# A state-space mixer on one core: convolution read from PSUM, decay rows broadcast by DMAs that ScalarE issues

**Profiler page.** How to read it: one execution, slowest core, us unless ns; L and a number is a source line. 1 busy time by engine, 2 the same in 40 slices (tenths; PEclk the granted TensorE clock), 3 DMA queues, 4 the chain that set the end, 5 groups by cost and what they waited for, 6 DMA issues and landing times.

```text
span 1869.1 us, 33087 instructions
## 1 busy us (share of the span) xinstructions
PE 1765.4 (94%) x10240; PEld 1449.8 (78%) x10240; DVE 1492.8 (80%) x2309; ACT 1211.4 (65%) x2607; POOL 1070.4 (57%) x657
## 2 busy tenths in 40 slices
PE   6789999999999999999999999999999998999988
PEld 6578777877788777887788777787778877788767
DVE  7678986789849987589876998588984988758984
ACT  3268773788637785488836776378764787458771
POOL 3237872477616774177733877157851677427873
PEclk9999999999999999999999999999999999999999
DMA  3321100200110000101002001010101001011003
GB/s 108 123 73 29 28 25 10 74 29 29 29 56 30 30 24 22 68 24 29 25 15 74 29 24 28 30 56 29 30 22 63 29 24 30 16 69 29 28 20 123
DMA packets 45083, 76.28 MB, mean 41 GB/s; under 512 B 16736, under 2 KB 18784, under 8 KB 43744
## 3 DMA queue, kind: packets, MB, share of 16 engines
q1 hardware_dynamic: 44896, 73.97, 12.4%
HBM read 67.14 MB, written 6.82 MB: 40 GB/s over the span
## 4 chain that ended last, share of the span: by engine, by line
PE 38%; issue 21%; POOL 19%; DVE 11%; ACT 6%; POOLq 0%; DMA 0%; DVEq 0%; ACTq 0%; SPq 0%
PE ps L796 15%; PE ps L768 15%; DVE acc L1101 7%; POOL wl L664 5%; POOL sqa L694 4%; POOL xdl L670 4%; POOL lm L678 3%; PE ps L844 2%; ACT lm L962 2%; POOL gT L685 2%; PE ps L831 1%; ACT zb L954 1%; DVE prev L1159 1%; PE ps L822 1%; DVE gT_r L1194 1%
## 5 line engine op out<-in xcount | busy, mean ns | idle before, releaser
L768 PE MATMUL ps<-xnT_hi,wh 128*128 128x512 f32 x1152 | 477.6, 415 | 26.4 <-issue 14.3
L768 PE MATMUL ps<-xnT_hi,wl 128*128 128x512 f32 x1152 | 454.6, 395 | 0.0
L768 PE MATMUL ps<-xnT_lo,wh 128*128 128x512 f32 x1152 | 453.7, 394 | 0.0
L1101 DVE SCALAR_TENSOR_TENSOR acc<-raw,cpar,acc 128x1024 f32<-128x1024 f32 x216 | 384.5, 1780 | 51.5 <-ACT acc L944 46.4
L962 ACT ACTIVATE lm<-ps,sTg 128x128 f32<-128x128 f32 x1024 | 290.9, 374 | 111.9 <-PE ps L831 110.5
L685 POOL TENSOR_TENSOR gT<-y,zb 128x512 f32<-128x512 f32 x128 | 242.7, 1896 | 178.9 <-DVE y L1182 178.9
L664 POOL TENSOR_TENSOR wl<-wraw,wh 128x512 fp32r<-128x512 f32 x144 | 251.5, 1746 | 154.5 <-ACT wh L935 154.5
L949 ACT ACTIVATE th<-acc 128x1024 f32<-128x1024 f32 x80 | 84.8, 1060 | 320.6 <-DVE acc L1101 320.6
L670 POOL TENSOR_TENSOR xdl<-xdt,sTg 128x512 f32<-128x512 f32 x128 | 137.2, 1072 | 257.9 <-DVE xdt L1140 257.9
L768 PEld LDWEIGHTS ps<-xnT_hi,wh 128*128 128x128 f32 x1152 | 218.9, 190 | 82.9 <-issue 30.2
L768 PEld LDWEIGHTS ps<-xnT_hi,wl 128*128 128x128 f32 x1152 | 218.7, 190 | 50.4
(11 more groups left out here) (219 smaller groups left out, 3325.2 us busy)
## 6 DMA issues: line engine op xcount, KB each, us to landing
wraw<-wt_in SPq DMA_DIRECT2D x147, 256.0 KB, 2.6
ow<-owt_in SPq DMA_DIRECT2D x8, 2048.0 KB, 7.4
xin<-x_in SPq DMA_DIRECT2D x8, 256.0 KB, 5.1
ffn_factor<-ff SPq DMA_DIRECT2D x8, 256.0 KB, 4.6
xc<-ffn_factor SPq DMA_DIRECT2D x8, 256.0 KB, 2.9
xc<-x_in SPq DMA_DIRECT2D x8, 256.0 KB, 3.0
out<-th SPq DMA_DIRECT2D x8, 256.0 KB, 2.0
token_scalars<-sT SPq DMA_DIRECT2D x1, 1536.0 KB, 5.7
```

The source lines that it names most:

```text
L768: mm = pe.matmul(bank(h), wt[:, n % 3, k * P:(k + 1) * P], xt[:, k, sl(h)], start=i == 0, stop=i == 3 * KT - 1)
L1101: did(dve.scalar_tensor_tensor(acc[:, :], raw[:, K - 1 - k:K - 1 - k + L], par[:, K - 1 - k:K - k], acc[:, :], ALU.mult, ALU.add), conv)
```

**Old kernel.**

- time, median of 3 runs: 1865.74 us (1864.17 to 1869.4)
- the profiled execution's own time: 1870.84 us
- its span: 1869.1 us
- granted clock of TensorE, mean: 0.988
- busy: TensorE, VectorE: 1765.4 us (94%), 1492.8 us (80%)
- busy: ScalarE, GpSimd: 1211.4 us (65%), 1070.4 us (57%)
- busy in 250 to 480 us: TensorE, VectorE, ScalarE, GpSimd: 221.38, 186.14, 157.50, 137.23 us of 230
- moved by DMA: 76.28 MB, mean 41 GB/s

**Task.**

```python
xn = layernorm(x)
proj = xn @ in_proj_w.T                    # gate 8192, x 8192, B 1024, C 1024, dt 128
xBC = silu(causal_conv(xBC, conv_w, K=4) + conv_b)      # depthwise, along the tokens
dt = softplus(dt + dt_bias);  cum = cumsum(dt * A) within chunks
scores = (C_i . B_j) * exp(cum_i - cum_j) * (j <= i) * dt_j
y = scores @ x  +  (C * exp(cum)) @ carried_state  +  D * x
g = y * silu(gate)
g = g * rsqrt(mean(g*g over the group) + eps) * norm_w
out = x + (g @ out_w.T) * silu(ffn(xn))
```

**Modification.** The copies to `raw` are gone: the x tile stays in PSUM, and each tap is read from there, shifted, over the two banks. Even tiles are projected into banks 0 and 1, odd tiles into banks 4 and 5. The row-spreading matmuls are gone, and with them `cg`, `one_head` and the split of cum. In their place a DMA reads two rows of cum from DRAM and writes them to all partitions of `cb`; SyncE issues the two of a group's first turn, ScalarE those of the later ones, in its own order. The sums of squares move to bank 7.

```diff
         def project(g, n, h):
-                if n == 0 or (n >= 4 and n % 2 == 0):
-                    need(pe, z_done, g, n - 4 + h + 1 if n else h - 1)
+                if n == 1:
+                    need(pe, z_done, g, h - 1)
+                elif n == 2:
+                    need(pe, conv, g, 3)
+                elif n == 3:
+                    need(pe, conv, g, 6)
+                elif n % 2 == 0:
+                    need(pe, conv, g, 3 * (1 + n // 2))
                 else:
-                    t = {1: 0, 2: 1}.get(n, 2 + (n - 3) // 2)
-                    need(pe, tap_out, g, 2 * t + h + 1)
+                    need(pe, z_done, g, n - 5 + h + 1)
...
-                        mm = pe.matmul(bank(h), wt[:, n % 3, k * P:(k + 1) * P], xt[:, k, sl(h)],
+                        mm = pe.matmul(bank(proj_bank(n, h)), wt[:, n % 3, k * P:(k + 1) * P], xt[:, k, sl(h)],
...
+        def proj_bank(n, h):
+            return 4 * (n % 2) + h
+        def proj_banks(n):
+            return ps[:, proj_bank(n, 0):proj_bank(n, 0) + 2, :].rearrange("p b t -> p (b t)")
+        def load_cum(eng, g, p, h):
+            eng.dma_start(cb[:, :, sl(h)], d["cum"][bass.ds(g * GH + 2 * p, 2), sl(h)].unsqueeze(0)
+                          .broadcast_to([P, 2, HALF])).then_inc(cum_in[h][0], 16)
...
         SyncE, group:
-                for s in range(2):
-                    sp.dma_start(cg[s * GH:(s + 1) * GH, :].bitcast(F32), d["hl"][s, bass.ds(g * GH, GH), :])\
-                        .then_inc(sc_in[0], 16)
+                for h in range(2):
+                    need(sp, decay, g, -2 + 2 * h)
+                    load_cum(sp, g, 0, h)
...
         TensorE:
-            def spread_(g, p, h, a):
-                need(pe, e_done, g, 4 * p + 2 * h + a - 1)
...
-                did(pe.matmul(bank(spread_bank(a)), one_head[:, 2 * p + a:2 * p + a + 1].broadcast_to([P, P]),
-                              cg[:, sl(h)], start=True, stop=True), spread)
...
         ScalarE, take:
-                did(act.copy(raw[:, K - 1 + h * HALF:K - 1 + (h + 1) * HALF], bank(h)), raw_out)
-                did(act.activation(acc[:, sl(h)], bank(h), ACT.Identity, bias=par[:, K:K + 1],
+                did(act.activation(acc[:, sl(h)], bank(proj_bank(n, h)), ACT.Identity, bias=par[:, K:K + 1],
                                    scale=par[:, K - 1:K]), tap_out)
...
         ScalarE, decays:
-                need(act, spread, g, 4 * p + 2 * h + a + 1)
+                need(act, cum_in[h], g, 16 * (p + 1))
...
-                cum = bank(spread_bank(a))
                 for c in range(CH):
-                    i = act.activation(lm[:, 2 * h + a, chunk(c)], cum[:, chunk(c)], ACT.Relu,
-                                       bias=sT[:, 0, h * CH + c, 2 * p + a:2 * p + a + 1], scale=-1.0)
+                    cc = h * CH + c
+                    i = act.activation(lm[:, 2 * h + a, chunk(c)], cb[:, a, chunk(cc)], ACT.Relu,
+                                       bias=sT[:, 0, cc, 2 * p + a:2 * p + a + 1], scale=-1.0)
...
-                did(act.activation(e2[rows, h, :], cum[rows, :], ACT.Exp), e_done)
+                did(act.activation(e2[rows, h, :], cb[rows, a, sl(h)], ACT.Exp), e_done)
...
         ScalarE, turns of a group:
                     decays(g, p, 1, 0)
+                    if more:
+                        need(act, decay, g, 4 * p + 2)
+                        load_cum(act, g, p + 1, 0)
                     decays(g, p, 1, 1)
...
                     take(g, 3 + p, 4 + 2 * p, 1)
+                    if more:
+                        need(act, decay, g, 4 * p + 4)
+                        load_cum(act, g, p + 1, 1)
...
         VectorE, convolve:
-                    did(dve.scalar_tensor_tensor(acc[:, :], raw[:, K - 1 - k:K - 1 - k + L],
-                                                 par[:, K - 1 - k:K - k], acc[:, :], ALU.mult, ALU.add), conv)
+                    did(dve.scalar_tensor_tensor(acc[:, k:], proj_banks(n)[:, 0:L - k],
+                                                 par[:, K - 1 - k:K - k], acc[:, k:], ALU.mult, ALU.add), conv)
```

More of the change, by code:

```diff
@@ L69, in prologue @@
         v, u, w1, lnw, d1, e0, rr = (sb(n, [P, L]) for n in ("dv", "du", "dw", "dln", "dd", "de", "dr"))
-        dt, cum = sb("dt", [P, L]), sb("cum", [P, L])
+        dt = sb("dt", [P, L])
         place = [c["late"]]
@@ L80, in late @@
             return t
-        chi, clo = late("chi", [P, L], F32R), late("clo", [P, L], F32R)
+        cum = late("cum", [P, L])
         cdec = late("cdecp", [P, NC])
@@ L93, in prologue @@
         sm, rs = sb("sm", [P, NC]), sb("rsm", [P, NC])
-        pick = sb("pick", [P, GH])
         s_x = [sem(f"x_loaded{m}") for m in range(NC)]
@@ L154, in _ @@
                 sp.dma_start(w[0][:, n % 2, :], d["wt"][n]).then_inc(s_aw[n % 2], 16)
[L156 to L160, removed]
+            sp.wait_ge(s_dv, 13)
+            sp.dma_start(d["cum"], cum[:, :]).then_inc(stored, 16)
+            sp.wait_ge(s_da, 5)
             sp.dma_start(d["cdec"].rearrange("c h -> h c"), cdec[:, :], allow_slow_non_contiguous=True).then_inc(stored, 16)
@@ L195, in _ @@
             pool.memset(c["ones"][:, :], 1.0).then_inc(s_const, 1)
-            pool.tensor_tensor(pick[:, :], ident[:, 0:GH], ident[:, GH:2 * GH], ALU.add).then_inc(s_const, 1)
-            pool.wait_ge(s_const, 16)
+            pool.wait_ge(s_const, 15)
             pool.affine_select(out=c["tri"][:, :], in_=c["tri"][:, :], compare_op=ALU.is_ge, fill=0.0, base=0,
                                pattern=[[1, P]], channel_multiplier=-1).then_inc(s_const, 1)
-            pool.tensor_copy(c["one_head"][:, :], pick[:, :]).then_inc(s_const, 1)
         @block.tensor
@@ L266, in T_ @@
                 if f == 0:
-                    pe.wait_ge(s_dv, 16)
-                    pe.wait_ge(s_da, 5)
+                    pe.wait_ge(s_dv, 14)
+                    pe.wait_ge(s_da, 4)
                     pe.wait_ge(s_hw, 2)
@@ L331, in _ @@
             act.wait_ge(s_dv, 13)
-            act.copy(chi[:, :], cum[:, :]).then_inc(s_da, 1)
-            act.wait_ge(s_dv, 16)
+            act.wait_ge(s_dv, 14)
             act.activation(d1[:, :], d1[:, :], ACT.Exp).then_inc(s_da, 1)
@@ L428, in _ @@
             link(dve.tensor_tensor_scan(cum[:, :], reset[:, :], w1[:, :], 0.0, ALU.mult, ALU.add))
-            dve.wait_ge(s_da, 4)
-            link(dve.tensor_tensor(clo[:, :], cum[:, :], chi[:, :], ALU.subtract))
-            link(dve.tensor_tensor(cum[:, :], chi[:, :], clo[:, :], ALU.add))
             cc = cum[:, :].rearrange("p (c t) -> p c t", t=CS)
@@ L482, in mixer @@
         (gT, gT_r), (ow, ow_r) = c["gT"], c["ow"]
-        ident, tri, ones, mhalf, one_head = (c[n] for n in ("ident", "tri", "ones", "mhalf", "one_head"))
+        ident, tri, ones, mhalf = (c[n] for n in ("ident", "tri", "ones", "mhalf"))
         cpar_b, cpar = c["cpar_b"], c["cpar"]
@@ L487, in mixer @@
         cdec = sb("cdecg", [P, NC, GH])
-        cg = sb("cg", [P, L], F32R)
-        raw = sb("raw", [P, K - 1 + L])
+        cb = sb("cb", [P, 2, L])
         acc = sb("acc", [P, L])
@@ L518, in mixer @@
         w_hi, w_lo = sem("w_hi", NT, AHEAD), sem("w_lo", NT, AHEAD)
-        sc_in, dn_in, ow_in = sem("sc_in", 64), sem("dn_in", 16), sem("ow_in", 16)
+        sc_in, dn_in, ow_in = sem("sc_in", 32), sem("dn_in", 16), sem("ow_in", 16)
+        cum_in = [sem(f"cum_in{h}", 16 * NP) for h in range(2)]
         ow_scaled = sem("ow_scaled", NP)
         projected = sem("projected", 2 * NT, 2)
-        raw_out, tap_out = sem("raw_out", 2 * (NP + 2)), sem("tap_out", 2 * (NP + 2))
+        tap_out = sem("tap_out", 2 * (NP + 2))
         conv, tanh_x, x_done = sem("conv", 3 * (NP + 2)), sem("tanh_x", NP + 2), sem("x_done", NP + 2)
@@ L528, in mixer @@
         chunk_states, state_step = sem("chunk_states", 2 * NP), sem("state_step", 13 * NP)
-        spread, lag = sem("spread", 4 * NP), sem("lag", 4 * NP)
-        decay, e_done = sem("decay", 4 * NP), sem("e_done", 4 * NP)
+        lag, decay, e_done = sem("lag", 4 * NP), sem("decay", 4 * NP), sem("e_done", 4 * NP)
         m_done, m_done_pool = sem("m_done", 3 * NP), sem("m_done_pool", NP)
@@ L568, in mixer @@
         OUT_BANKS = (2, 3, 6, 7)
+        VAR_BANK = 7
+        def proj_bank(n, h):
+            return 4 * (n % 2) + h
+        def proj_banks(n):
+            return ps[:, proj_bank(n, 0):proj_bank(n, 0) + 2, :].rearrange("p b t -> p (b t)")
         def ow_high(p):
@@ L592, in g_low @@
             return gT_r[:, p, chunk(m)]
-        def spread_bank(a):
-            return 4 + a
+        def load_cum(eng, g, p, h):
+            eng.dma_start(cb[:, :, sl(h)], d["cum"][bass.ds(g * GH + 2 * p, 2), sl(h)].unsqueeze(0)
+                          .broadcast_to([P, 2, HALF])).then_inc(cum_in[h][0], 16)
         block = ctx.enter_context(nc.Block())
@@ L614, in group @@
                 if first:
-                    sp.wait_ge(const[0], 3)
-                    sp.wait_ge(stored, 16 * (4 + NC))
```

(63 more changed lines are left out.)

**Forecast.** TensorE and VectorE were taken to share the 19.7 us turn, TensorE alone setting about 18.2 us after. Gains of 1.3 to 1.7 us over 64 turns make 83 to 109 us; taking 95 gives 1771 us, 8 in 10 between 1742 and 1820.

**After the run.** Faster: a run takes 6.7% less time than it did.

The kernel takes 1741.88 us (median of 4, 1740.59 to 1745.29), before 1867.57 us on the same chip. The ratio is 0.9332, 95% interval 0.9311 to 0.9353: 6.7% faster.

A forecast was written before the change was run, and what follows sets the result against it.

The forecast's parts named there:

- the split of the sum: Per channel-block turn: 0.8 us matmul work, 0.4 us waiting, 0.1 to 0.5 us TensorE's small waits; together 1.3 to 1.7 us.
- the spreading matmuls: Four row-spreading matmuls a turn on TensorE; removing them was to save 0.8 us of work and 0.4 us of waiting.
- the shorter chain: Chain through ScalarE and VectorE, ending over 2 us earlier; TensorE's small waits on it were to give 0.1 to 0.5 us.
- the chain over VectorE: ScalarE's two evictions, three convolution passes, tanh and silu before the next transposes; VectorE was to get back 1.6 us a turn.
- the exponential: TensorE's wait for the exponential that frees the spreading matmuls' bank: 26.2 us in all, 0.4 us a turn.
- 64 such turns: Turns of the channel-block loop, 19.7 us each, some 1260 us of the span; the gain was multiplied over all 64.
- The pass itself: Convolution pass on VectorE: 1780 ns before, to come near 1.25 us when read from PSUM.
- the pass in the silu: Pass of the same width over two inputs in the silu, 1217 ns, set beside the convolution pass of 1780 ns.
- The added DMAs: Two 512 KB broadcasts a turn, issued by ScalarE about 10 us before use, to land unseen in 3 to 4 us.
- The rival of 1900 us: Broadcasts land late or hold up weight tiles, each turn waiting 2 us longer than it gains; slower was given 0.09.

**Why the forecast had the direction right and the size too small.**

**The main cause.** The gain comes from reading the taps of the convolution from PSUM: VectorE's passes and GpSimd's instructions no longer hold each other up, and TensorE alone sets the turn. With the copies to SBUF and the taps from them put back, and all else as after, the kernel took 1882 us instead of 1742, slower than before the change (ratio 1.0072). The passes carry most of it: passes from SBUF alone gave 1837 us (+96), the copies alone 1774 us (+32).

**Why a pass is shorter.** A pass from the copy has two inputs in SBUF, one from PSUM has one. From SBUF it took 1780 ns in the mean, 1277 at the least and 2210 at the most; from PSUM 1273 to 1285 ns always. The excess follows GpSimd. In the first group of the kernel before, one GpSimd subtraction fell into three passes; this is the timeline of the two engines there:

```profile
89.46 2.16 POOL L664 TENSOR_TENSOR wl<-wraw,wh 128x512 fp32r<-128x512 f32 x1
...
87.88 4.83 DVE L1101 SCALAR_TENSOR_TENSOR acc<-raw,cpar_b,acc 128x1024 f32<-128x1024 f32 x3 [11.42 <-ACT acc L944]
```

The three took 4.83 us instead of 3.92, and the subtraction 2.16 instead of 1.30 us. In a turn, with GpSimd at work all through, they took 5.75 us, and GpSimd's two sums 4.25 instead of 2.53. One by one, in the turn of the kernel before, two sums of GpSimd and the second and third pass of VectorE:

```profile
905.57 2.02 POOL L694 TENSOR_TENSOR sqa<-sqa,sqb 128x512 f32<-128x512 f32 x1 [1.20 <-ACT sqb L975]
...
906.47 2.21 DVE L1101 SCALAR_TENSOR_TENSOR acc<-raw,cpar,acc 128x1024 f32<-128x1024 f32 x1
...
907.56 2.27 POOL L694 TENSOR_TENSOR sqa<-sqa,sqb 128x512 f32<-128x512 f32 x1
...
908.71 2.20 DVE L1101 SCALAR_TENSOR_TENSOR acc<-raw,cpar,acc 128x1024 f32<-128x1024 f32 x1
```

They end at 907.59, 908.68, 909.83 and 910.91 us, each some 1.1 us after the one of the other engine. So the two engines take turns, one instruction at a time, and each instruction's time holds its wait for the other. The Trainium skill, SBUF — State Buffer, "Who interferes with whom", says that a VectorE instruction with two SBUF inputs contends with a GpSimd instruction that reads SBUF, and one with at most one such input doesn't, outside certain modes. The traces agree on both sides: the passes from PSUM are flat, and GpSimd's sums and subtractions beside them are short.

**The step that failed: the split of the sum.** The forecast gave 1.2 us of a turn's gain to the spreading matmuls (0.8 us of work, 0.4 of waiting) and 0.1 to 0.5 us to the shorter chain. It had the end right: TensorE alone sets the turn after the change. But it read the matmuls as what was gained, and the chain over VectorE as a small rest. With the matmuls replaced by DMAs, and taps and banks as before, the kernel took 1883 us against 1869 (ratio 1.0074), so this part of the change bought nothing by itself. Before the change VectorE (17.80 us busy in a turn of 19.69), GpSimd (15.39 us) and the waits between them, ScalarE and TensorE set the turn. Only once the passes were short did TensorE's work count: four matmuls put back into each turn of the kernel after cost 43 us (1785 us), not the 51 (64 x 0.8) that the forecast gave them.

**The size.** Forecast was a turn of 18.2 us after, measured 17.72: 1.97 us less than before, not 1.5. TensorE's idle time of 0.78 us went, where the forecast had 0.4 us for the exponential and 0.1 to 0.5 for the rest; its busy time fell by 1.19 us, where the forecast had 0.8. It counted 64 such turns, but the last of a group convolves nothing, and the first steps of a group gain less; the 56 steps inside the groups gave 101 us together. That this comes near the forecast's 95 us is luck: too little gain a turn, times too many turns. The 31 us that were missing lie mostly where it took nothing: 15 us over the last turns and the heads, and 9 us before the first turn. With the passes alone put back to SBUF, the stretches over last turns and heads took 591 us again (589 before, 574 after), and the first xdt stayed at 109.9 us. So the 15 us come from the passes as well, and the 9 us don't; which part of the shorter prologue gave them was not tested.

**The pass itself** was sized rightly, 1.25 us forecast and 1.28 measured, against 1.78, but the forecast gave no reason why one from PSUM should be shorter. It took its size from the pass in the silu, which also has two SBUF inputs: that one took 1215 to 1226 ns always, because in a turn it starts first, and GpSimd's instruction beside it took 2.18 us, where others of its kind took as little as 1.27. The saving on VectorE in a turn came out smaller than the 1.6 us forecast, 17.80 - 16.73 = 1.07 us. VectorE's product with the scores took part of it back: two of them took 2.0 us where two had taken 1.28, since the first now meets GpSimd's scaling of xdt.

**The added DMAs** cost nothing visible, as forecast. 512 KB landed in 3.9 us (3 to 4 forecast), some 8 us before their use, and the weight tiles came 0.5 us later without being waited for: 1.4 us of waits for them in the whole run, before 0.5. The rival of 1900 us, late broadcasts or tiles, did not appear; 2 us a turn more than the gain would have been 128 us in 64 turns and some 1994 us, and 1900 stands for half a microsecond. That ScalarE issues them is no part of the gain: with SyncE issuing, the time was 1742.5 us.

**Left open.** Why the broadcast alone costs 14 us is argued only. In that run VectorE's product with the scores takes 953 instead of 722 ns, and ScalarE's decays take 392 ns from SBUF instead of 374 from PSUM; no run took these apart. Nor was it tested what the passes from PSUM give while TensorE still spreads the rows, or how much of the 96 us is VectorE's and how much GpSimd's.

**What to carry to other kernels.**

Where TensorE is 94% busy and another engine 80%, the average doesn't say which one sets a turn: add up one turn for each engine, with its waits, and look at who waits for whom. What a change is worth depends on what is the limit when it comes: replacing the matmuls by DMAs cost 14 us while the passes came from SBUF, and the same number of matmuls put back cost 43 us once the passes came from PSUM. The two runs are not exact opposites, since the second keeps the DMAs. An elementwise instruction with two SBUF inputs beside a busy GpSimd is a candidate for reading one input from PSUM, if a bank can be kept free that long; here the banks came from the matmuls that the DMAs replaced.

**What the runs showed of the hardware that was not expected.**

- Putting back work does not give back the time it was counted at: four matmuls of 0.23 us each (0.92 us) added 0.70 us a turn, as the idle time ahead of the weight loads of the state products shrank from 23.6 to 5.3 us in the run.
- VectorE and GpSimd take turns instruction by instruction where they collide, with ends some 1.1 us apart, and it costs both sides: GpSimd's sum of squares took 2001 ns beside passes from SBUF and 1288 ns beside passes from PSUM, its subtraction 1746 and 1296 ns. GpSimd lost 195 us of busy time (1070.4 to 875.6), and with VectorE's passes alone put back to SBUF it had 1070.3 again.
- 67 MB of broadcasts on top of 76 MB, at 81 instead of 41 GB/s in the mean, moved the landing of the 256 KB tiles from 2.6 to 3.1 us only. With all DMAs in SyncE's queue it was 3.8 us, and the time the same (1742.5 us).
